# Expert stages as an engine loop over chunks of five batches, and a setup that waits for less

## The chip, the cores and the metric

The kernel runs on one core of one Trainium2 chip. The metric is the device time of one execution in microseconds (us). A core has five engines with a program each, tied together only by semaphores: TensorE (PE) multiplies, VectorE (DVE) and ScalarE (ACT) compute on SBUF and PSUM, GpSimd (POOL) computes on SBUF and issues indirect transfers, SyncE (SP) issues transfers.

## The reference

The input is x, 32 batches of 256 tokens with 128 channels, float32. Six layers follow, each a residual on x:

1. a feed-forward layer (128 to 512 to 128, gelu, weights turned to their sign times a mean),
2. a gated attention unit in groups of 32 tokens, with a relative position bias taken from a table of 32 buckets,
3. the same feed-forward layer again,
4. a mixture of experts: a router gives 8 logits a token, the best two are taken, a softmax over the two gives their weights; each expert is `(x W_fc) * (x W_gate)`, silu, times `W_proj`, hidden width 512. An expert takes at most 76 rows a batch (1.2 x 2 x 256 / 8); rows over that are dropped,
5. linear attention with 16 heads,
6. the mixture of experts again.

## The kernel before, in words

x stays in SBUF the whole time, as 64 tiles of 128 tokens, with 5 spare batches of zeros behind it (`X_TILES`, line 27). `program` (line 1707) runs `setup_stage` and then the six stages one after the other; a stage is a block in which every engine has a program, and the next block starts when all engines have ended theirs. Every stage but the expert stage is an engine loop already (`Fori`): the instructions of one or two batches stand once and the loop runs over them, with semaphore values counted from the loop's register (`Signal.at`, line 58).

**Setup** (lines 98 to 218). SP issues, in this order, the sign weights, x in four parts, the one-hot table of the position bias, all resident weights (line 141), and two transfers of zeros over the DRAM buffers `rows_in` and `rows_out` (line 147); then it waits for the weights. VectorE takes the statistics of the 64 tiles of x (line 208) and makes four constants once all weights are in (lines 211 to 215). TensorE first makes the position bias from the one-hot table (line 175, 32 products), then transposes the feed-forward weights (line 180).

**Expert stage** (`moe_stage`, line 1231), run twice. The rows of an expert over all batches are a column of 32 x 76 = 2432. They are cut in 7 chunks (`CHUNKS`, line 1208: 128, 256, 512, 512, 512, 384, 128 rows). A unit is one expert in one chunk, 56 in all; a unit has 4 slots. In a slot TensorE multiplies one quarter of the hidden width (`up`, line 1459: one product for `W_fc`, one for `W_gate`), ScalarE adds the bias of the first (line 1530) and VectorE multiplies the two (`multiply`, line 1625). Two PSUM banks alternate for each, so `up` of slot n waits for the product of slot n - 2. After the last slot of a unit TensorE transposes the rows of the next unit (line 1450) and makes the down-projection of the one before (`down`, line 1473), and VectorE adds its bias (`bias_out`, line 1636). SP loads the rows of two units ahead and stores the results.

Batches reach `rows_in` by routing: `normalise` (line 1574, VectorE), `transpose_x` (line 1416) and `router` (line 1427, TensorE), `choose` (line 1583, VectorE) one batch at a time; then, once for all batches of a chunk, `choose_masks` (line 1600), `count` (line 1435, TensorE) and `assign` (line 1612). GpSimd scatters the normalised rows with 4 indirect transfers a batch (line 1378). When a chunk's results are in `rows_out`, GpSimd gathers them, again 4 transfers a batch (line 1388), and VectorE adds them to x with their weights (`combine`, line 1645). The first chunk needs two batches. A table that is worked out in Python (`slots_of`, line 1310) says in which slot each of these steps stands; the whole stage is then written out without a loop. Each engine runs its list in order: what stands behind a waiting instruction waits too.

## Time and profile before

| | us |
|---|---|
| median of 3 runs (lowest to highest) | 2418.07 (2416.84 to 2420.27) |
| the profiled execution | 2414.44 |
| its span in the trace | 2412.6 |

| engine | busy us | share | instructions |
|---|---|---|---|
| TensorE, matmul | 2194.7 | 91% | 14962 |
| TensorE, weight load | 1731.9 | 72% | 14962 |
| VectorE | 1360.0 | 56% | 4148 |
| ScalarE | 1314.9 | 55% | 2617 |
| GpSimd | 557.5 | 23% | 586 |

Busy shares are means over stages with different limits. In the 40 slices of the span (60.3 us each) the page's row of DMA digits, in tenths, is `9600000000232322210000000000000012233233`: transfers fill the first slice and most of the second, and run at 2 or 3 tenths in the expert stages. The first feed-forward instruction starts at 67.4 us; the expert stages span about 550 to 1061 and 1898 to 2408 us. The granted TensorE clock is 0.97 of full speed on the mean. In the timelines a row with "x4" is four merged instructions; "[0.30 <-DVE ...]" is the idle time of the engine before it and what ended it. "SPq" is SP's queue of issues. A float32 product shows as two matmuls (x2).

### The profile page before, as it was taken

The page shows a single profiled execution, that of the slowest core. Times are in us where ns is not written, and L with a number is a line of the kernel's source. Part 1 is how long each engine was busy: PE and PEld are TensorE (multiplying, and loading weights), DVE is VectorE, ACT ScalarE, POOL GpSimd, SP SyncE. Part 2 cuts the span into 40 slices and gives each one's busy share as a digit, 9 for nine tenths or more (in the row PEclk, how much of TensorE's full clock was granted, in tenths as well). Part 3 has the DMA queues.
Part 4 walks back from the last instruction along what each step waited for, and adds up shares of the span by engine and source line. Part 5 has one row for each costly group of instructions (what it writes and reads, how often), then busy time and mean ns, then how long its engine had stood idle before and what let it go on. Part 6 is the DMA issues. An engine that isn't in the chain of part 4 may idle for free.

```text
span 2412.6 us, 46392 instructions
## 1 busy us (share of the span) xinstructions
PE 2194.7 (91%) x14962; PEld 1731.9 (72%) x14962; DVE 1360.0 (56%) x4148; ACT 1314.9 (55%) x2617; POOL 557.5 (23%) x586
## 2 busy tenths in 40 slices
PE   2797999895999999949999999999999589999996
PEld 2696999794866666737787787777877477666675
DVE  2686777674554544545655655556556365554554
ACT  0674555673554444536666666666666255444453
POOL 0001222002574642440000000000000165464344
PEclk9998999997999999979999999999999799999998
DMA  9600000000232322210000000000000012233233
GB/s 336 254 0 1 0 0 0 0 0 23 69 85 65 83 78 57 75 39 1 0 0 0 0 0 0 0 0 0 0 0 0 10 56 74 68 90 89 66 92 88
DMA packets 123296, 108.51 MB, mean 45 GB/s; under 512 B 14300, under 2 KB 102868, under 8 KB 122784
## 3 DMA queue, kind: packets, MB, share of 16 engines
q1 hardware_dynamic: 106816, 79.64, 10.7%
q0 software_dynamic: 16384, 27.68, 4.6%
q8 instruction: 49, 0.80, 0.1%
q14 instruction: 47, 0.39, 0.1%
HBM read 52.36 MB, written 60.82 MB: 47 GB/s over the span
## 4 chain that ended last, share of the span: by engine, by line
PE 46%; issue 5%; DVE 3%; POOL 1%; DMA 1%; ACT 0%; POOLq 0%; DVEq 0%; ACTq 0%; SPq 0%
PE lin_bank L884 9%; PE lin_bank L892 8%; PE lin_bank L954 5%; PE lin_bank L930 5%; PE moe_bank L1480 4%; PE moe_bank L1466 4%; PE moe_bank L1470 4%; PE lin_bank L917 3%; PE lin_bank L946 3%; POOL moe_landed L1394 1%; DVE lin_heads L1145 1%; POOL rows_in L1384 1%; PE moe_bank L1456 1%; PE moe_bank L1424 0%; DMA moe_landed<-rows_out,moe_take_at 0%
## 5 line engine op out<-in xcount | busy, mean ns | idle before, releaser
L1384 POOL DMA_INDIRECT rows_in<-moe_xn,moe_put_at x256 | 250.6, 979 | 1195.4 <-DVE moe_put_at L1620 1121.1
L1536 ACT ACTIVATE moe_fc<-moe_bank,all_b_fc 128x512 f32<-128x512 f32 (+3 forms) x448 | 245.8, 550 | 352.2 <-PE moe_bank L1466 313.2
L1632 DVE SCALAR_TENSOR_TENSOR moe_act<-moe_bank,all_b_moe_gate,moe_fc 128x512 f32<-128x512 f32 (+3 forms) x448 | 256.0, 576 | 260.0 <-PE moe_bank L1470 205.7
L1470 PE MATMUL moe_bank<-moe_rowsT,all_w_gate 128*128 128x512 f32 (+3 forms) x896 | 340.9, 463 | 7.7 <-DVE moe_act L1632 7.6
L1466 PE MATMUL moe_bank<-moe_rowsT,all_w_fc 128*128 128x512 f32 (+3 forms) x896 | 345.7, 468 | 2.2 <-ACT moe_rowsT L1528 2.1
L1394 POOL DMA_INDIRECT moe_landed<-rows_out,moe_take_at x256 | 256.8, 1003 | 267.5 <-issue 259.9
L1480 PE MATMUL moe_bank<-all_w_proj,moe_act 128*128 128x128 f32 x2432 | 290.9, 276 | 1.0 <-DVE moe_expert_out L1641 1.0
L1480 PEld LDWEIGHTS moe_bank<-all_w_proj,moe_act 128*128 128x128 f32 x2432 | 281.2, 192 | 1.6 <-ACT moe_act L1543 1.3
L1470 PEld LDWEIGHTS moe_bank<-moe_rowsT,all_w_gate 128*128 128x128 f32 x896 | 162.5, 193 | 124.9 <-issue 91.3
L1466 PEld LDWEIGHTS moe_bank<-moe_rowsT,all_w_fc 128*128 128x128 f32 x896 | 151.7, 194 | 67.2 <-issue 48.8
L930 PEld LDWEIGHTS lin_bank<-lin_kv,lin_qT 128*128 128x128 f32 x1024 | 149.3, 191 | 64.6 <-issue 60.9
L1024 ACT ACTIVATE lin_neg<-lin_bank 128x512 f32<-128x512 f32 x256 | 151.7, 593 | 77.3 <-PE lin_bank L892 65.4
L1543 ACT ACTIVATE moe_act<-moe_act 128x1024 f32<-128x1024 f32 (+3 forms) x224 | 174.9, 781 | 33.2 <-DVE moe_act L1632 32.7
L1641 DVE TENSOR_TENSOR moe_expert_out<-moe_bank,all_b_proj 128x512 f32<-128x512 f32 (+3 forms) x112 | 58.2, 519 | 193.0 <-PE moe_bank L1480 184.3
L1028 ACT ACTIVATE lin_neg<-lin_neg 128x512 f32<-128x512 f32 x256 | 156.7, 625 | 4.0
L930 PE MATMUL lin_bank<-lin_kv,lin_qT 128*128 128x130 f32 x1024 | 157.0, 275 | 0.9 <-DVE lin_heads L1145 0.4
L1054 ACT ACTIVATE lin_gate_tanh<-lin_bank,all_bg_half 128x256 f32<-128x256 f32 x256 | 107.0, 471 | 92.6 <-PE lin_bank L892 91.8
L439 ACT ACTIVATE ffn_hT<-ffn_bank,all_b,all_alpha 128x256 f32<-128x256 f32 x256 | 123.8, 564 | 15.4 <-PE ffn_bank L395 15.4
L884 PE MATMUL lin_bank<-all_wv,lin_xT 128*128 128x512 f32 x256 | 130.5, 593 | 1.8 <-DVE lin_k_feat L1125 1.8
L892 PE MATMUL lin_bank<-lin_xT,all_wq 128*128 128x256 f32 x512 | 131.1, 379 | 0.0
L884 PE MATMUL lin_bank<-all_wk,lin_xT 128*128 128x512 f32 x256 | 130.0, 611 | 0.5 <-ACT lin_xT L1020 0.5
L954 PEld LDWEIGHTS lin_bank<-all_wo,lin_gated 128*128 128x128 f32 x1024 | 125.8, 194 | 4.2 <-DVE lin_gated L1154 1.0
(206 smaller groups left out, 3695.0 us busy)
## 6 DMA issues: line engine op xcount, KB each, us to landing
moe_rows<-rows_in SPq DMA_DIRECT2D x48, 256.0 KB, 3.4
rows_out<-moe_expert_out SPq DMA_DIRECT2D x48, 256.0 KB, 2.5
rows_in<-all_zeros SPq DMA_DIRECT2D x1, 9728.0 KB, 41.8
rows_out<-all_zeros SPq DMA_DIRECT2D x1, 9728.0 KB, 67.3
rows_in<-moe_xn,moe_put_at POOLq DMA_INDIRECT x256
moe_landed<-rows_out,moe_take_at POOLq DMA_INDIRECT x256, 2.8
moe_rows<-rows_in SPq DMA_DIRECT2D x16, 192.0 KB, 2.8
rows_out<-moe_expert_out SPq DMA_DIRECT2D x16, 192.0 KB, 2.1
```

What stands on the lines that cost most here:

```text
L884: nc.tensor.matmul(bank[j][:, :], xT[:, t * P:(t + 1) * P], w[:, h * HU:(h + 1) * HU], start=True, stop=True).then_inc(done.sem, 1)
L892: last = nc.tensor.matmul(bank[j][:, i * SEQ:(i + 1) * SEQ], w[:, c * P:(c + 1) * P], xT[:, :], start=True, stop=True)
L930: last = nc.tensor.matmul(bank[4 + n % 2][:, i * 2 * DH1:(i + 1) * 2 * DH1], qT[:, p, t * P:(t + 1) * P], kv[:, p, :], start=True, stop=True)
L954: last = nc.tensor.matmul(bank[6][:, t * DIM:(t + 1) * DIM], gT[:, p, t * P:(t + 1) * P], k.wo[:, p, :], start=(p == 0), stop=(p == PAIRS ...
L1384: nc.gpsimd.indirect_dma_start(k.rows_in, bass.IndirectOffsetOnAxis(put_at[:, i, h:h + 1], 0), xn[:, b % XN, t, :], None, bounds_check=ROW ...
L1394: nc.gpsimd.indirect_dma_start(landed[:, b % LANDED, t, h, :], None, k.rows_out, bass.IndirectOffsetOnAxis(take_at[:, i, h:h + 1], 0), bou ...
L1466: nc.tensor.matmul(bank[FC + j % 2][:, 0:c.width], k.w_fc[:, e, j * P:(j + 1) * P], rowsT[:, i % 2, 0:c.width], start=True, stop=True).the ...
L1470: nc.tensor.matmul(bank[GATE + j % 2][:, 0:c.width], k.w_gate[:, e, j * P:(j + 1) * P], rowsT[:, i % 2, 0:c.width], start=True, stop=True) ...
L1480: last = nc.tensor.matmul(bank[OUT][:, j * DIM:(j + 1) * DIM], act_in[:, i % 2, h, j * P:(j + 1) * P], k.w_proj[:, e * MC + h, :], start=( ...
L1536: nc.scalar.activation(fc[:, j, 0:c.width], bank[FC + j % 2][:, 0:c.width], ACT.Identity, bias=k.b_fc[:, e * MC + j:e * MC + j + 1]).then_ ...
L1543: nc.scalar.activation(a, a, ACT.Silu).then_inc(act_sb, 1)
L1632: nc.vector.scalar_tensor_tensor(act_in[:, i % 2, j, 0:c.width], bank[GATE + j % 2][:, 0:c.width], k.b_moe_gate[:, e * MC + j:e * MC + j + ...
```

## The change

In setup the two zero transfers move from SP's queue there to SP's queue in the gated attention stage. Parts 3 and 4 of x are issued by ScalarE. The end of setup waits for the parameters of the first feed-forward stage alone; the rest is waited for inside that stage. The position bias is no longer made by TensorE from a one-hot table but by GpSimd, in the first feed-forward stage (`group_bias`), from a table of bucket numbers.

The expert stage becomes one `phase` for a chunk of five batches: 384 rows for each expert (380 used), 7 phases, the last with two batches and 152 columns. Phase 0 and the last one are written out, phases 1 to 5 are a loop of each engine. `rows_in` and `rows_out` grow to 8 x 384 rows an expert. Routing is done per batch, from `normalise` to `assign`: a phase routes five batches, which start in slots 0, 3, 8, 13 and 26, each step one slot later than the one before; where two steps share a slot, the earlier batch's comes first. Six batches are routed ahead of phase 0, and five must be scattered before it loads its first rows. Rows and results have 4 buffers instead of 2, the gathered rows 5 instead of 4, the normalised rows 5 instead of 14. SP loads three units ahead. The indices and weights of the chunk being gathered are copied to fixed places (`take_tables`) at each phase's start. After the last phase the three last batches of chunk 5 are combined, then the tables are copied, then the last two batches are gathered.

```diff
+                for i in range(2):
                     sp.dma_start(k.x[:, 16 * i:16 * i + 16, :], xv[:, 16 * i:16 * i + 16, :]).then_inc(x_in[i], 16)
-                sp.dma_start(onehot[:, :, :], d["bucket_onehot"]).then_inc(bias_in, 16)
-                sp.dma_start(rel[:, :], d["rel"]).then_inc(bias_in, 16)
-                sp.dma_start(k.pos_bias[:, :], d["off_block"]).then_inc(bias_in, 16)
-                for dst, src in k.resident + [(tri[:, :], d["tri"])]:
-                    sp.dma_start(dst, src).then_inc(rest_in, 16)
-                    n_rest[0] += 16
-
-                sp.wait_ge(zeros_set, 1)
-                for t in (k.rows_in, k.rows_out):
-                    rows = t.rearrange("(p n) d -> p (n d)", p=P).rearrange("p (m w) -> p m w", w=512)
-                    sp.dma_start(rows, k.zeros[:, None, :].broadcast_to([P, ROWS * DIM // P // 512, 512])).then_inc(k.zeroed, 16)
-                sp.wait_ge(rest_in, n_rest[0])
+                sp.dma_start(k.b1[:, :], d["b1"]).then_inc(b_in, 16)
+                sp.dma_start(k.b2[:, :], d["b2"]).then_inc(b_in, 16)
+                sp.dma_start(k.pos_bias[:, :], d["off_block"]).then_inc(k.rest_in, 16)
+                sp.dma_start(k.rel[:, :], d["rel"].rearrange("n o -> o n").broadcast_to([P, BUCKETS])).then_inc(k.rest_in, 16)
+                for dst, src in k.resident:
+                    sp.dma_start(dst, src).then_inc(k.rest_in, 16)
 
             @block.gpsimd
             def _(pool):
-                nc.gpsimd.memset(k.zeros[:, :], 0.0).then_inc(zeros_set, 1)
...
+                for i in range(2, 4):
+                    act.dma_start(k.x[:, 16 * i:16 * i + 16, :], xv[:, 16 * i:16 * i + 16, :]).then_inc(x_in[i], 16)
...
             @block.tensor
             def _(pe):
-                pe.wait_ge(bias_in, 48)
-                for i in range(GROUP):
-                    last = nc.tensor.matmul(bank[2][:, i:i + 1], onehot[:, i, :], rel[:, :], start=True, stop=True)
-                last.then_inc(bias_ps, 1)
...
-                dve.wait_ge(rest_in, n_rest[0])
-                nc.vector.tensor_copy(k.tri[:, :], tri[:, :]).then_inc(prepared, 1)
-                nc.vector.memset(k.ones[:, :], 1.0).then_inc(prepared, 1)
+                dve.wait_ge(b_in, 32)
                 nc.vector.tensor_scalar(k.b2_half[:, :], k.b2[:, :], 0.5, None, ALU.mult).then_inc(prepared, 1)
-                nc.vector.tensor_scalar(k.bg_half[:, :], k.bg[:, :], 0.5, None, ALU.mult).then_inc(prepared, 1)
-                dve.wait_ge(prepared, 8)
+                dve.wait_ge(prepared, 6)
...
+def group_bias(k, pool, step):
+
+    nc = k.nc
+    n = 0
+    pool.wait_ge(k.rest_in, k.rest_n)
+    nc.gpsimd.memset(k.bias_sum[:, :], 0.0).then_inc(step, 1)
+    for i in range(BUCKETS):
+        nc.gpsimd.tensor_scalar(k.bias_one[:, i % 2, :], k.buckets[:, :], float(i), k.rel[:, i:i + 1], ALU.is_equal, ALU.mult).then_inc(step, 1)
+        n += 2
+        pool.wait_ge(step, n)
+        nc.gpsimd.tensor_tensor(k.bias_sum[:, :], k.bias_sum[:, :], k.bias_one[:, i % 2, :], ALU.add).then_inc(step, 1)
...
+                if first:
+                    sp.wait_ge(k.rest_in, k.rest_n)
+
+            @block.gpsimd
+            def _(pool):
+                if first:
+                    group_bias(k, pool, bias_step)
...
+                if first:
+                    dve.wait_ge(k.rest_in, k.rest_n)
+                    nc.vector.tensor_copy(k.tri[:, :], k.tri_in[:, :]).then_inc(late, 1)
+                    nc.vector.memset(k.ones[:, :], 1.0).then_inc(late, 1)
+                    nc.vector.tensor_scalar(k.bg_half[:, :], k.bg[:, :], 0.5, None, ALU.mult).then_inc(late, 1)
+                    dve.wait_ge(late, 3)
...
+                for rows in (k.rows_in, k.rows_out):
+                    flat = rows.rearrange("(p n) d -> p (n d)", p=P).rearrange("p (m w) -> p m w", w=512)
+                    sp.dma_start(flat, k.zeros[:, None, :].broadcast_to([P, ROWS * DIM // P // 512, 512])).then_inc(k.zeroed, 16)
...
-CHUNKS = (128, 256, 512, 512, 512, 384, 128)
-ROUTE_IN = {0: ((1, 0, 2), (2, 14, 2)), **{c: ((c + 2, 2, 3),) for c in range(1, len(CHUNKS) - 2)}}
-COMBINE_IN = {1: (29, 1), 2: (14, 2), 3: (12, 2), 4: (12, 2), 5: (7, 3), 6: (17, 8)}
-EXPERT_ROWS = BATCHES * CAP
...
-
-
-class Chunk:
-
...
+LINKS = 6
+ROUTE_SLOTS = (0, 3, 8, 13, 26)
+COMBINE_SLOTS = (17, 20, 24, 27, 30)
+LAST_COMBINES = (20, 27)
+POOL_ORDER = (("scatter", 0), ("scatter", 1), ("scatter", 2), ("kept", 0), ("gather", 0), ("scatter", 3), ("gather", 1),
+              ("scatter", 4), ("gather", 2), ("gather", 3), ("gather", 4))
 
...
+    for i, first in enumerate(ROUTE_SLOTS):
+        for lag, what in enumerate(("norm", "transpose", "router", "mask", "count", "assign")):
+            route_at.setdefault(first + lag, []).append((what, i))
...
+                def load(c, i):
+                    e, ahead = i % EXPERTS, i // EXPERTS
+                    blocks = BLOCKS if ahead else blocks_of(c)
                     if e == 0:
-                        sp.wait_ge(scattered[c.n % 2], scattered_at(c.n))
-                    if i >= 2:
-                        sp.wait_ge(rowsT_ps, i - 1)
-                    sp.dma_start(rows[:, i % 2, 0:c.blocks, :],
-                                 src[e, c.first:c.first + c.width, :].rearrange("(j p) d -> p j d", p=P)).then_inc(loaded[i % 2], 16)
...
+                        for j in range(SET):
+                            sp.wait_ge(scattered[j], moved_batches(c + ahead))
+                            hold_wait()
+                    sp.wait_ge(rowsT_ps.sem, rowsT_ps.at(c, j=i - DEEP))
+                    hold_wait()
+                    sp.dma_start(rows[:, i % DEEP, 0:blocks, :],
+                                 chunk_rows(src, e, c + ahead, blocks)).then_inc(loaded[i % DEEP], 16)
+
+                def keep(c, i):
+                    e, before = i % EXPERTS, int(i < 0)
+                    blocks = BLOCKS if before else blocks_of(c)
+                    sp.wait_ge(down_sb.sem, down_sb.at(c, j=i))
+                    hold_wait()
+                    sp.dma_start(chunk_rows(dst, e, c - before, blocks),
+                                 expert_out[:, i % DEEP, 0:blocks, :]).then_inc(kept[i % DEEP], 16)
...
+                def phase(c):
+                    for i in range(EXPERTS):
+                        if i + 3 < EXPERTS or not (isinstance(c, int) and c == LAST):
+                            load(c, i + 3)
+                        if i or not (isinstance(c, int) and c == 0):
+                            keep(c, i - 1)
+                    if out is not None and not (isinstance(c, int) and c in (0, LAST)):
+                        store(c, 1)
...
+                    load(0, i)
+                phase(0)
+                with sp.Fori(1, LAST) as c:
+                    phase(c)
+                phase(LAST)
...
+                def rows_kept(c, before=1):
+                    for i in range(DEEP):
+                        pool.wait_ge(kept[i], moved_rows(c, EXPERTS - DEEP + i) - before * PER_BUFFER)
+                        hold_wait()
+                    pool.wait_ge(taken.sem, taken.at(c, lag=-before))
+                    hold_wait()
+
+                def phase(c, scatters=True):
+                    order = POOL_ORDER if scatters else [w for w in POOL_ORDER if w[0] == "gather"]
+                    for what, j in order:
+                        if what == "scatter":
+                            scatter(c, SET + j)
+                        if what == "kept":
+                            rows_kept(c)
+                        if what == "gather":
+                            gather(c, j)
...
+                for j in range(2 * SET):
+                    scatter(0, j)
+                with pool.Fori(1, LAST) as c:
+                    phase(c)
+                rows_kept(LAST)
+                for j in range(SET):
+                    gather(LAST, j)
+                rows_kept(LAST, before=0)
+                for j in range(LAST_SET):
+                    gather(LAST, j, before=0)
...
+                def count(c, i):
+                    pe.wait_ge(mask_sb.sem, mask_sb.at(c, j=item(i)))
+                    if not (isinstance(c, int) and c < 0 and i < 0):
+                        pe.wait_ge(routed.sem, routed.at(c, j=item(i) - 1))
...
+                def phase(c, routing=True):
+                    for s in range(SLOTS_PER):
+                        e = s // MC
+                        up(c, e, s % MC)
+                        if routing:
+                            for what, i in route_at.get(s, ()):
+                                if what == "router":
+                                    router(c, i)
+                                if what == "transpose":
+                                    transpose_x(c, i)
+                                if what == "count":
+                                    count(c, i)
                         if s % MC == MC - 1:
-                            if i + 1 < UNITS:
-                                transpose_rows(i + 1)
-                            if i:
-                                down(i - 1)
-                down(UNITS - 1)
+                            if e + 1 < EXPERTS or not (isinstance(c, int) and c == LAST):
+                                transpose_rows(c, e + 1)
+                            if e or not (isinstance(c, int) and c == 0):
+                                down(c, e - 1)
+
...
+                transpose_rows(0, 0)
+                phase(0)
+                with pe.Fori(1, LAST) as c:
+                    phase(c)
+                phase(LAST, routing=False)
+                down(LAST, EXPERTS - 1)
...
+                def normalise(c, i):
+                    j = place(i)
+                    if not (isinstance(c, int) and c < 0 and i < SET - 1):
+                        dve.wait_ge(scattered[j], moved_batches(c + (1 if j == 0 else 0)))
+                    for t in range(TILES):
...
+                def choose(c, i):
+                    if not (isinstance(c, int) and c < 0 and i < 0):
+                        dve.wait_ge(shared.sem, shared.at(c, j=item(i) - 1))
+                    dve.wait_ge(logits_ps.sem, logits_ps.at(c, j=item(i)))
...
+                            last.then_inc(half_sum.sem, 1)
+                            dve.wait_ge(half_sum.sem, half_sum.at(c, j=j - before * SET))
+                    last.then_inc(combined.sem, 1)
+                    dve.wait_ge(combined.sem, combined.at(c, j=j - before * SET))
+                    for t in range(TILES):
+                        at = x_tile(c, j - before * SET, t)
+                        nc.vector.bn_stats(k.stats[:, at, :], k.x[:, at, :])
+
+                def phase(c, routing=True, combines=COMBINE_SLOTS):
+                    if not (isinstance(c, int) and c == 0):
+                        take_tables(c)
+                    for s in range(SLOTS_PER):
+                        e = s // MC
+                        multiply(c, e, s % MC)
+                        if routing:
+                            for what, i in route_at.get(s, ()):
+                                if what == "norm":
+                                    normalise(c, i)
+                                if what == "router":
+                                    choose(c, i)
+                                if what == "mask":
+                                    choose_masks(c, i)
+                                if what == "assign":
+                                    assign(c, i)
+                        if s in combines:
+                            combine(c, combines.index(s))
+                        if s % MC == MC - 1 and (e or not (isinstance(c, int) and c == 0)):
+                            bias_out(c, e - 1)
+
+                normalise(-1, -1)
+                for i in range(-1, SET):
+                    if i + 1 < SET:
+                        normalise(-1, i + 1)
+                    choose(-1, i)
+                    choose_masks(-1, i)
+                    assign(-1, i)
+                phase(0, combines=[])
+                with dve.Fori(1, LAST) as c:
+                    phase(c)
+                phase(LAST, routing=False, combines=LAST_COMBINES)
+                bias_out(LAST, EXPERTS - 1)
+                for j in range(len(LAST_COMBINES), SET):
+                    combine(LAST, j)
+                dve.wait_ge(combined.sem, combined.at(LAST, j=-1))
+                take_tables(LAST, before=0)
+                for j in range(LAST_SET):
+                    combine(LAST, j, before=0)
+                dve.wait_ge(combined.sem, combined.at(LAST, j=LAST_SET - 1))
+                nc.vector.memset(k.flag[:, :], 0.0).then_inc(taken.sem, 1)
+                dve.wait_ge(taken.sem, taken.at(LAST, j=2))
```

## Rows read from the trace of the kernel before

**Rows 1.** Windows view, the first 60 us: busy time, clock, DMA share, GB/s

```profile
0.00:60.00 60.00, 15.71 (x72) 15.29 (x72) 17.94 (x77) 4.25 (x9) 1.11 (x6) 1.00 0.99 336
```

**Rows 2.** Timeline of the setup: start us, us, engine, line, operation

```profile
2.38 10.31 SPq L136 DMA_DIRECT2D all_x<-in_x  x4
21.18 3.19 DVE L208 BATCH_NORM_STATS2 all_stats<-all_x 128x6 f32<-128x128 f32 x16 [1.35 <-DMA all_x<-in_x]
23.80 13.81 PE L175 MATMUL setup_bank<-setup_rel,setup_bucket_onehot 32*128 32x1 f32 x64 [23.80 <-DMA all_pos_bias<-in_off_block]
31.89 0.49 SPq L141 DMA_DIRECT2D setup_tri<-in_tri  x1
33.13 33.43 SPq L147 DMA_DIRECT2D rows_out<-all_zeros  x1
67.44 0.29 DVE L255 TENSOR_TENSOR ffn_mean<-all_stats 128x74 f32<-128x74 f32 x1 [16.91 <-remote]
```

**Rows 3.** Waits of SP: us in total, times, longest

```profile
SPq L320 <- PEq L320: 245.5, 2, 122.7
```

**Rows 4.** Timeline of the first expert stage's start

```profile
553.86 1.12 DVE L283 TENSOR_SCALAR moe_xn<-all_x,moe_mean,moe_rstd 128x128 f32<-128x128 f32 x4
556.73 0.17 DVE L1591 TENSOR_TENSOR moe_logits<-moe_bank,all_b_router 128x16 f32<-128x16 f32 x1 [1.75 <-PE moe_bank L1431]
559.61 0.23 DVE L1615 TENSOR_TENSOR moe_masked<-moe_bank,moe_mask 128x64 f32<-128x64 f32 x1 [0.56 <-PE moe_bank L1447]
560.55 0.16 DVE L1623 TENSOR_SCALAR moe_prob<-moe_tanh_gap 128x4 f32<-128x4 f32 x1
561.53 1.23 POOL L1384 DMA_INDIRECT rows_in<-moe_xn,moe_put_at  x1 [135.54 <-DVE moe_put_at L1620]
570.73 0.97 POOL L1384 DMA_INDIRECT rows_in<-moe_xn,moe_put_at  x1 [0.30 <-issue]
574.76 0.47 PE L1456 MATMUL moe_bank<-all_ident,moe_rows 128*128 128x128 f32 x1 [15.19 <-DMA moe_rows<-rows_in]
```

**Rows 5.** Windows of its seven chunks (0, 4, 5, 6 and the sum)

```profile
574.80:617.40 42.60, 35.77 (x314) 31.72 (x314) 27.08 (x150) 23.42 (x68) 16.73 (x17) 0.94 0.14 40
852.50:940.50 88.00, 88.00 (x431) 56.87 (x430) 42.82 (x102) 43.03 (x59) 31.91 (x32) 1.00 0.26 70
940.50:1010.00 69.50, 67.47 (x362) 49.62 (x361) 35.02 (x82) 34.81 (x57) 28.16 (x28) 1.00 0.27 71
1010.00:1043.30 33.30, 31.19 (x249) 28.93 (x247) 17.61 (x55) 19.89 (x58) 16.79 (x17) 1.00 0.27 68
sum 468.50, PE 454.12 PEld 329.70 DVE 243.95 ACT 238.20 POOL 234.62; mean PE 64.87 PEld 47.10 DVE 34.85 ACT 34.03 POOL 33.52
```

**Rows 6.** Timeline of a 384-column unit with a combine

```profile
2327.63 0.81 PE L1466 MATMUL moe_bank<-moe_rowsT,all_w_fc 128*128 128x384 f32 x2
2329.22 0.62 DVE L1632 SCALAR_TENSOR_TENSOR moe_act<-moe_bank,all_b_moe_gate,moe_fc 128x384 f32<-128x384 f32 x1 [0.83 <-PE moe_bank L1470]
2329.76 1.25 DVE L1650 SCALAR_TENSOR_TENSOR all_x<-moe_landed,moe_prob,all_x 128x128 f32<-128x128 f32 x4
2331.45 1.12 DVE L1632 SCALAR_TENSOR_TENSOR moe_act<-moe_bank,all_b_moe_gate,moe_fc 128x384 f32<-128x384 f32 x2
2335.86 0.81 PE L1466 MATMUL moe_bank<-moe_rowsT,all_w_fc 128*128 128x384 f32 x2
```

**Rows 7.** Timeline of a 256-column unit, the wait of TensorE in it

```profile
624.06 0.44 PE L1424 MATMUL moe_bank<-all_ident,moe_xn 128*128 128x128 f32 x2 [0.30 <-DVE moe_xn L283]
```

**Rows 8.** Timeline of the first expert stage's end

```profile
1056.76 1.00 POOL L1394 DMA_INDIRECT moe_landed<-rows_out,moe_take_at  x1 [0.31 <-issue]
1059.56 1.27 DVE L1650 SCALAR_TENSOR_TENSOR all_x<-moe_landed,moe_prob,all_x 128x128 f32<-128x128 f32 x4 [3.64 <-DMA moe_landed<-rows_out,moe_take_at]
```

**Rows 9.** The attention loop: window of 780 us; VectorE's wait on itself

```profile
1100.00:1880.00 780.00, 778.03 (x5984) 614.02 (x5984) 447.48 (x1254) 503.04 (x1013) 0.00 (x0) 1.00 0.00 0
...
DVE all_stats L295 <- DVE all_x L1160: 4.8, 31, 0.2
```

692 lines of the change are left out of this document (311 added, 381 removed).

## The prediction

> **What bounds the kernel now.** I read the page first: TensorE busy in 91% of the span, DMA small except at the start, and the chain of waits made mostly of TensorE pieces. So I asked stage by stage where TensorE is not the limit. Setup: the first 60 us are a DMA stretch [rows 1]. The expert stages: one timeline of their start, a table of windows by chunk, timelines of single units, and one of their end [rows 4 to 8]. The two expert stages are near copies (first matmul of the first at 574.8 us, its seven chunks 468.5 us), so I work out one and double it.
>
> **Part 1, setup.** The first feed-forward instruction waits until 67.44 [rows 2] for SP alone: x has landed by 21.18, the last normal weight is issued at 31.89, and then the second zero transfer holds SP's queue from 33.13 to 66.56. TensorE also spends 23.8 to 37.6 on the 64 one-hot matmuls. The change takes the zero transfers, those matmuls and the wait for all weights out. What is late next:
> - SP: 3 issues to 2.2, two x issues at 10.31/4 = 2.6 each, then 32 small ones (4 plus 28 residents) at about 0.48 (0.49 in the row): 2.2 + 5.2 + 15.4 = 23.
> - VectorE: four groups of statistics at 3.19. The last group of x landed at 21.18 [rows 2] with one queue feeding; the DMA share is 0.99 [rows 1], so a second queue (ACT's) brings no bytes sooner, it changes their order: if the two share evenly, groups 1 and 3 arrive near 12 and groups 2 and 4 near 20. VectorE takes them in order, so 20 + 3 x 3.19 = 29.6. If order is kept it ends at 24.4, as now.
> I take 29.6, plus the 0.9 from SP's end to the first instruction (66.56 to 67.44): 30.4 instead of 67.4, **-37 us**; bounds -42 (24.4) and -31 (weights contend with x for another 6 us).
> The work moved behind: the relative bias is now 69 small GpSimd instructions in the first feed-forward stage, hidden by its 122.7 us on TensorE; three constants at its end, 0.4 on VectorE, not hidden: **+0.5**. The zero transfers (now 12.6 MB each, 384 x 8 rows an expert instead of 2432) go on SP in the gated-attention stage. Nothing there uses DMA. Their cover is 236 us against about 100 (today's two start at 32.4 and are done before 120, where the page's DMA digit is 0); and they cost the engines nothing, since today the first feed-forward stage runs with them in flight and takes 122.7, as the second does without them [rows 3].
>
> **Part 2, start of an expert stage, +14.8 each.** Today two batches are routed in one set: first indices at about 560.5, GpSimd scatters 8 times, 1.28 apart after the first (561.53 to 571.71), first row transpose at 574.76, 3.05 after the last scatter [rows 4]. The new chunk 0 waits for five batches: 20 scatters. One batch is routed a little sooner (selection 556.73 to 557.58, masks 0.5, count, assignment from 559.61 in 1.10 with its last row at 560.55): first scatter near 560.8. Each later batch costs a chain of 0.85 + 0.5 + 0.4 + 1.1 + 0.5 = 3.4, less than the 5.1 of its four scatters, so GpSimd sets the pace: 560.8 + 25.5 = 586.3, + 3.05 = 589.5, against 574.75.
>
> **Part 3, the stretch from there to the last matmul, 468.5 now [rows 5].** Pure TensorE time. A three-block unit takes 8.17 (2327.63 to 2335.86, here 8.23) [rows 6]; in proportion a block is 2.72. A routed batch adds 0.92 (chunk 4 in the fifth window: 88.0 - 8 x 4 x 2.72 = 0.96, with one batch in it). After: 48 units at 8.17 = 392.2; the last chunk, 152 columns: 8 matmuls at 0.645 x 152/384 = 0.255, two transposes 0.22, 16 down-projections at 0.112 = 4.05 a unit, 32.4, and 2 for its latencies, as the 128-column unit runs at 3.06 instead of 2.72 (the 33.3 us of the last window hold two wider down-projections as well); 30 batches routed inside the six full chunks (five of the rows are the spare tiles: batches up to 35 are run through) = 27.6. Sum 454. The narrow chunk 0 (42.6 us for 21.8 of blocks, and 10 routed batches) goes, so with no new wait the stretch is **14 shorter**.
>
> New waits, from the order of the slots. In a slot that TensorE begins at u, the product on VectorE starts at u + 1.59 and takes 0.62 (2327.63, 2329.22); TensorE is through the next slot at u + 2.58 [rows 6]. A normalise behind the product ends at about u + 2.7, so its transpose costs 0.15; a 256-column chunk shows this wait today, 0.30 idle before a transpose [rows 7]. The normalise is 0.56 (1.12 for two batches) [rows 4]. The change puts the assignment of the batch before (1.0 to 1.3) in front of the normalise in slots 8 and 13: the transposes of slots 9 and 14 then come at u + 3.9, **1.3 lost each**. In slot 5 the assignment (1.1 plus waits) is followed by the next selection (0.85 plus waits); product 6 ends at u + 5.0, masks at 5.6, and TensorE asks for them (count, slot 7) at u + 2 x 1.29 + 0.45 + 1.29 = 4.3: **1.3 lost**. Three small cases at 0.15, and combines in slots 20 and 24: today 1.69 behind a product (2329.76 to 2331.45) costs 0.06; its two self-waits against registers instead of constants make it 0.2. Sum about 4.7 a chunk; I take 4.3, since product and normalise overlap by 0.07 each: six chunks, +26. A self-wait against a register costs about 0.15 [rows 9], and sits in these numbers. GpSimd has 20 scatters and 20 gathers in about 74 us: 51.6, and the order leaves each gather about a slot before its combine; SP has 16 issues. Both hidden; if one is late, combine waits and 1 to 2 us a chunk come on top. Loop edges: 1 in all by [rows 9]. Stretch: 454 + 26 + 1 = 481, **+12.5** (481 - 468.5); bounds -14 (no stall) and +22 (5.3 a chunk, plus 2 a chunk).
>
> The page shows the attention stage as a loop of 31 rounds with TensorE busy without a gap at the edge; its waits of VectorE on itself are all of 0.15 [rows 9]. The Trainium skill, "Runtime: NRT & Kernel Launch", section Instruction fetch mechanics, says that a taken branch to a target outside the two-page window stalls on a fetch, and so prefers unrolled code. The expert loop's body is longer than any now, so that trace doesn't refute it.
>
> **Part 4, end of an expert stage, +3 each.** Now: last matmul ends 1043.3, gathers follow each other every 1.30 to 1057.8, the last combine starts 1059.56 [rows 8], all over at 1061.4: 18.1. After: three combines of chunk 5 wait behind the last bias (5.7), then VectorE copies the tables (0.4), and only then GpSimd may start the last 8 gathers (10.4), 1.6 to land, 1.8 to combine: 0.7 + 5.7 + 0.4 + 0.7 + 10.4 + 1.4 + 1.8 = 21.1.
>
> **Sum.** -37 + 0.5 + 2 x (14.8 + 12.5 + 3) = +24.1. The profiled execution took 2414.4 (span 2412.6): 2438.5. The median shown is 3.6 above it: **2442**.
>
> **Rivals.** Changes within 5 us (0.2%) can't be told from none.
> - *Balanced pipeline, faster.* VectorE's lag is absorbed (stretch -14 to -6): -37 + 0.5 + 2 x (17.8 - 12) = -25, some 2393. For: at 384 columns VectorE idles 35.02 busy in 69.5 us, and a combine every third slot costs 0.06 [rows 5, 6]. Against: a transpose asks for its own batch within one slot, which two slots of buffering don't help, and rows 7 show it. Decides at about 1.9 of stall a chunk: below it the kernel gets faster.
> - *Cancelled.* Stalls near 2 a chunk: stretch 0, -37 + 0.5 + 35.6 = -1: 2417.
> - *The loop's edge is dear.* Each of 10 back edges (5 a stage) stops TensorE for about a small transfer, some 2 us (3.05 from scatter's end to transpose holds two of them): +20 on the forecast, 2462. For: the long body. Against: rows 9's loop.
> - *Setup doesn't shrink,* because x on two queues or the weights delay it: at -31 only 6 more; in the ranges.
>
> **Chances.** Forecast 0.50, dear edge 0.10, cancelled 0.13, faster 0.27. Slower 0.60, same 0.13, faster 0.27. The likeliest case's own range is 2424 to 2458; for 8 in 10 I go to 2390 (a tenth below: the no-stall bound is 2389) and 2466.
>
> **What would show it.** First feed-forward instruction near 30; first row transpose about 36 after the norm's start, not 21; TensorE waiting for L283's successor twice a chunk and for the mask once, 1.3 each; full chunks near 74 us apart; 18 to 21 us from last matmul to the stage's last combine. Wrong if chunks run at 70 or less, or if a gap of 1 us or more stands at every back edge.

## The result: 2529 us, slower by 110

After: 2528.96 us (median of 8 runs, 2525.7 to 2531.9). Before, beside it: 2418.77 (2416.8 to 2420.6). Ratio 1.0456, 95% interval 1.0444 to 1.0467. Forecast 2442, range 2390 to 2466: wrong in size, and outside the range.

The profile page of the kernel after, its first rows and the two queues that carry instructions (packets, MB, share):

```profile
span 2525.1 us, 51601 instructions
PE 2238.7 (89%) x15148; PEld 1762.5 (70%) x15148; DVE 1463.2 (58%) x4886; ACT 1328.1 (53%) x2681; POOL 608.5 (24%) x679
q14 instruction: 75, 0.61, 0.1%
q8 instruction: 25, 0.41, 0.1%
```

Where the 112.5 us between the two spans (2525.1 and 2412.6) lie. In each trace I read the start of the stage's first statistics, the first row transpose, the end of the last matmul and the start of the next stage:

| part | before | after | change | forecast |
|---|---|---|---|---|
| to the first expert stage | 549.8 | 513.5 | -36.4 | -36.5 |
| start of expert stage, first / second | 24.9 / 24.7 | 40.2 / 39.9 | +15.3 / +15.1 | +14.8 each |
| stretch, first / second | 468.5 / 469.0 | 518.3 / 529.7 | **+49.8 / +60.7** | +12.5 each |
| end, first / second | 22.3 / 22.3 | 26.1 / 25.9 | +3.8 / +3.6 | +3 each |
| attention stage between | 831.0 | 831.5 | +0.5 | 0 |

Every part but one came out within 1 us. The stretch holds the miss. The setup of after (timeline; it answers to [rows 2]): the last input part that VectorE has to wait for has landed at 19.98, the statistics run through from there, and the first feed-forward instruction starts at 32.25 instead of 67.44. It waits for SyncE, which issues its last constant from 31.17 to 31.62, not for VectorE, done at 29.5. SyncE is late because the first small transfer behind its two input parts holds the queue for 7.02 us (first row). That is the 1.9 us between 30.4 forecast and 32.25.

```profile
8.93 7.02 SPq L130 DMA_DIRECT2D all_b<-in_b  x1
19.98 9.38 DVE L188 BATCH_NORM_STATS2 all_stats<-all_x 128x6 f32<-128x128 f32 x48 [0.76 <-DMA all_x<-in_x]
31.17 0.45 SPq L135 DMA_DIRECT2D all_tri_in<-in_tri  x1
32.25 0.29 DVE L232 TENSOR_TENSOR ffn_mean<-all_stats 128x74 f32<-128x74 f32 x1 [2.77 <-remote]
```

The first expert stage of after, windows view from one row transpose of expert 0 to the next: start, chunks 0 to 5, last chunk (it answers to [rows 5]; busy time by engine, then PEclk, DMA share, GB/s):

```profile
513.45:553.68 40.23, 11.38 (x79) 9.13 (x79) 19.93 (x132) 5.80 (x15) 22.63 (x23) 0.50 0.11 34
553.68:625.71 72.03, 68.02 (x362) 47.10 (x363) 33.51 (x130) 36.86 (x66) 16.52 (x17) 0.97 0.19 54
625.71:701.60 75.89, 71.44 (x410) 51.26 (x409) 44.86 (x169) 36.60 (x67) 39.84 (x40) 1.00 0.27 72
701.60:782.90 81.30, 73.11 (x410) 52.27 (x409) 45.85 (x173) 36.67 (x67) 39.86 (x40) 0.98 0.25 67
782.90:864.10 81.20, 73.09 (x410) 52.27 (x409) 45.85 (x173) 36.65 (x67) 39.85 (x40) 0.98 0.24 66
1028.11:1072.00 43.89, 42.07 (x322) 37.70 (x320) 21.69 (x67) 22.56 (x58) 20.17 (x20) 1.00 0.30 76
```

Chunk 0, outside the loop, takes 72.0, the loop's first round 75.9, each later one 81 to 82 (83 to 85 in the second expert stage). The instructions of a round are the same, 172 profiled ones of VectorE (the rows' 169 and 173 come from where TensorE's transposes cut the windows); what differs is whether VectorE has just jumped back. At such a jump, VectorE's timeline, first expert stage:

```profile
704.82 0.56 DVE L1696 TENSOR_TENSOR moe_expert_out<-moe_bank,all_b_proj 128x384 f32<-128x384 f32 x1 [0.50 <-PE moe_bank L1519]
708.01 0.18 DVE L1703 COPY moe_take_now<-moe_take_at 128x20 uint32 x1 [2.62 <-issue]
708.43 0.62 DVE L1686 SCALAR_TENSOR_TENSOR moe_act<-moe_bank,all_b_moe_gate,moe_fc 128x384 f32<-128x384 f32 x1
710.74 0.61 DVE L1636 TENSOR_SCALAR moe_xn<-all_x,moe_mean,moe_rstd 128x128 f32 x2 [1.69 <-issue]
```

and TensorE's beside it:

```profile
706.56 0.81 PE L1509 MATMUL moe_bank<-moe_rowsT,all_w_gate 128*128 128x384 f32 x2
711.48 0.56 PE L1467 MATMUL moe_bank<-all_ident,moe_xn 128*128 128x128 f32 x2 [4.11 <-DVE moe_xn L1636]
711.83 1.49 PE L1506 MATMUL moe_bank<-moe_rowsT,all_w_fc 128*128 128x384 f32 x2
713.11 1.49 PE L1509 MATMUL moe_bank<-moe_rowsT,all_w_gate 128*128 128x384 f32 x2
719.46 0.81 PE L1506 MATMUL moe_bank<-moe_rowsT,all_w_fc 128*128 128x384 f32 x2
```

"Issue" means that nothing in the profile holds VectorE: inputs there, buffers free, no instruction. It stands still twice, 2.62 and 1.69. TensorE, which jumped back about then without a gap, runs dry for 4.11 behind the normalised tile, and its next products take 1.49 instead of 0.81: the granted clock is 0.53 there, near the 1.2 GHz level, and 1.00 on either side.

```profile
700.00:707.00 7.00, 7.00 (x47) 5.33 (x46) 4.37 (x17) 3.62 (x8) 1.74 (x2) 1.00 0.10 28
711.40:715.00 3.60, 3.52 (x10) 2.32 (x10) 0.77 (x2) 1.69 (x3) 0.00 (x0) 0.53 0.00 0
719.40:722.00 2.60, 2.60 (x19) 1.71 (x18) 1.18 (x2) 1.04 (x3) 0.00 (x0) 1.00 0.20 56
```

In the second expert stage the second stall is longer and comes earlier, and TensorE waits 6.59:

```profile
2208.61 0.18 DVE L1703 COPY moe_take_now<-moe_take_at 128x20 uint32 x1 [2.55 <-issue]
2213.09 0.18 DVE L1704 COPY moe_prob_now<-moe_prob 128x20 f32 x1 [4.31 <-issue]
2214.64 0.69 PE L1467 MATMUL moe_bank<-all_ident,moe_xn 128*128 128x128 f32 x2 [6.59 <-DVE moe_xn L1636]
```

VectorE's waits over the whole run give the count (us in total, times, longest): 8 first stalls for 4 back edges in each of two stages, 4 second stalls of either kind.

```profile
DVE moe_take_now L1703 <- issue: 20.9, 8, 2.8
DVE moe_prob_now L1704 <- issue: 17.1, 4, 4.4
DVE moe_xn L1636 <- issue: 6.6, 4, 1.7
```

The instruction packets say what VectorE stands still for. At each of the 8 edges a packet of 8 KB starts on queue q14 2.0 to 2.1 us before the first instruction behind the jump, and another 1.8 to 1.9 us before the instruction that ends the second stall (at 706.0 and 708.9 for the edge shown). With VectorE's loop written out (run 1 below) q14 carries 47 packets in place of 75, about 2 a chunk in place of 5. So I read both stalls as waits for code.

### The profile page after: what moved, and what is told of

It is laid out like the page before. It is cut to its first block and busy times, and to the rows that moved or that the text cites. A ratio compares the mean times of both kernels' runs of the same rounds, so it can differ in the third digit from the quotient of the medians.

```text
span 2525.1 us, 51601 instructions
## 1 busy us (share of the span) xinstructions
PE 2238.7 (89%) x15148; PEld 1762.5 (70%) x15148; DVE 1463.2 (58%) x4886; ACT 1328.1 (53%) x2681; POOL 608.5 (24%) x679
## 3 DMA queue, kind: packets, MB, share of 16 engines
q1 hardware_dynamic: 113376, 84.78, 10.7%
## 5 line engine op out<-in xcount | busy, mean ns | idle before, releaser
L1583 ACT ACTIVATE moe_fc<-moe_bank,all_b_fc 128x384 f32<-128x384 f32 (+1 forms) x448 | 247.5, 552 | 374.3 <-PE moe_bank L1506 351.7
L1686 DVE SCALAR_TENSOR_TENSOR moe_act<-moe_bank,all_b_moe_gate,moe_fc 128x384 f32<-128x384 f32 (+1 forms) x448 | 258.1, 580 | 245.2 <-ACT moe_fc L1583 125.9
L1506 PE MATMUL moe_bank<-moe_rowsT,all_w_fc 128*128 128x384 f32 (+1 forms) x896 | 356.8, 481 | 3.0 <-ACT moe_rowsT L1576 3.0
L1509 PE MATMUL moe_bank<-moe_rowsT,all_w_gate 128*128 128x384 f32 (+1 forms) x896 | 348.3, 471 | 7.1 <-DVE moe_act L1686 7.1
L1519 PE MATMUL moe_bank<-all_w_proj,moe_act 128*128 128x128 f32 (+1 forms) x2560 | 305.8, 275 | 1.2 <-DVE moe_expert_out L1696 1.2
L1519 PEld LDWEIGHTS moe_bank<-all_w_proj,moe_act 128*128 128x128 f32 (+1 forms) x2560 | 292.3, 187 | 4.2 <-issue 1.7
L1424 POOL DMA_INDIRECT moe_landed<-rows_out,moe_take_now x256 | 258.3, 1009 | 134.0 <-issue 76.5
L1589 ACT ACTIVATE moe_act<-moe_act 128x768 f32<-128x768 f32 (+1 forms) x224 | 176.1, 786 | 39.5 <-DVE moe_act L1686 39.3
L1696 DVE TENSOR_TENSOR moe_expert_out<-moe_bank,all_b_proj 128x384 f32<-128x384 f32 (+1 forms) x112 | 60.2, 538 | 166.8 <-PE moe_bank L1519 166.7
L1154 DVE TENSOR_SCALAR lin_den<-lin_bank 128x4 f32<-128x4 f32 x256 | 40.2, 157 | 156.4 <-PE lin_bank L944 156.3
```

Source lines behind the costliest of these rows:

```text
L1424: nc.gpsimd.indirect_dma_start(landed[:, j, t, h, :], None, k.rows_out, bass.IndirectOffsetOnAxis(take_now[:, j * TILES + t, h:h + 1], 0), ...
L1506: nc.tensor.matmul(bank[FC + j % 2][:, 0:w], k.w_fc[:, e, j * P:(j + 1) * P], rowsT[:, e % 2, 0:w], start=True, stop=True).then_inc(fc_ps. ...
L1509: nc.tensor.matmul(bank[GATE + j % 2][:, 0:w], k.w_gate[:, e, j * P:(j + 1) * P], rowsT[:, e % 2, 0:w], start=True, stop=True).then_inc(ga ...
L1519: last = nc.tensor.matmul(bank[OUT][0:n, j * DIM:(j + 1) * DIM], act_in[:, e % 2, h, lo:lo + n], k.w_proj[:, e * MC + h, :], start=(h == 0 ...
L1583: nc.scalar.activation(fc[:, j, 0:w], bank[FC + j % 2][:, 0:w], ACT.Identity, bias=k.b_fc[:, e * MC + j:e * MC + j + 1]).then_inc(fc_sb.se ...
L1589: nc.scalar.activation(a, a, ACT.Silu).then_inc(act_sb.sem, 1)
```

## The experiments

A "unit" below is the time from one expert's first row transpose to the next one's. Ratios are to the kernel before, with 95% intervals. "Written out" means `for c in range(1, LAST)` in the source, without a loop on the chip.

**1 to 3. Whose loop costs.**

```diff
-                with dve.Fori(1, LAST) as c:
+                for c in range(1, LAST):
                     phase(c)
```

The first run does this on VectorE alone, the second on the other four engines alone, the third on all five.

> The kernel after, with VectorE's loop over the middle chunks of both expert stages written out in Python; the other four engines keep their loops. Theory A (each of the 8 back edges stalls VectorE for 2.6 + 1.7 to 4.3 us before it can issue the next chunk's first instructions, TensorE then waits for the normalised tile and runs at its lower clock for some us: 5.3 to 6 us an edge in the first expert stage, about 8.6 to 9 in the second, some 57 us in all): 2529 - 57 = 2472 us, first unit of a chunk about 9.5 us instead of 14.8 to 18.4. Rival B (the edges of all engines cost together, VectorE's is only the one that shows): under 20 us less, above 2509. Rival C (the per-batch order of the routing, not the loop, is the excess): within 5 us of 2529.

> The kernel after, with the expert loops of TensorE, ScalarE, GpSimd and SyncE written out in Python; VectorE alone keeps its loop. Theory A (VectorE's back edge alone): within 6 us of the kernel after, 2523 to 2535. Rival B (all engines' edges together): 20 to 57 us less, 2472 to 2509.

> The kernel after with no loop in the expert stages, every engine's seven chunks written out. Theory A: the same as with VectorE's alone written out, 2472 us within 5. Rival B: 10 us or more below that. What then stays over the kernel before (2418.8) is the per-batch order: 2472 + 35 of setup - 2418.8 = 88 us by the kernel after's own rows (two starts of +15, last chunks, ends, routing stalls).

Measured: 2455.96 (1.0158, 1.0141 to 1.0175), 2526.57 (1.0446, 1.0428 to 1.0463) and 2451.97 (1.0138, 1.0121 to 1.0155). VectorE's loop alone costs 73.0 us; the other four together cost 2.4, or 4.0 with VectorE's gone, both no more than the scatter of single runs (6.2 us from lowest to highest for the kernel after, 6.5 for run 1). Theory A holds, rivals B and C fall. Its size was 57 expected against 73, so runs 1 and 3 missed their 2472 by 16 and 20. (Run 3 lies more than 10 us below 2472, as its rival B had it, but only 4.0 below run 1, which is what that rival was about.) Summed over the eight chunks behind a back edge, the first unit is 58.8 longer than without a loop (15.15 on average in the first stage and 17.87 in the second, against 9.16). The other 14 are spread over the ten loop chunks: second to fourth unit 10.24, 10.36, 10.53 in the loop, 10.01, 10.05, 10.16 without. The first round of the loop, which no jump precedes, is longer by the same amount (75.9 against 74.2). That this is addresses and waits going through registers is argued from the edit, not shown by itself. TensorE had 410 matmuls and 409 weight loads a round against VectorE's 172 profiled instructions and jumped for nothing. The 16 KB packets on q8 show no fetch in its loop: there are 25 in all, none between 701.7 and 1044.3 us, and 51 once the other four engines are written out. The Trainium skill, "Runtime: NRT & Kernel Launch", section Instruction fetch mechanics, gives TensorE four times the instruction memory of most engines; that fits these packets, which don't show the memory itself.

**4. The setup alone**: the kernel before with the new setup, gau stage's zeroing and late constants, its own expert stages.

> The kernel before, its expert stages untouched, with the setup part of the change alone (constants loaded last and waited for in the first feed-forward stage, two of four input loads issued by ScalarE, the group bias on GpSimd, row tensors zeroed in the gau stage). The prediction's term: 35 to 37 us less, 2382 to 2384. Rival: part of the 35 us seen in the kernel after comes back where the experts' row tensors are smaller or other stages wait for late constants, above 2390.

Measured: 2382.65 (0.9847, 0.983 to 0.9863), 36.1 under the kernel before. The term is right and independent of the rest. This is the fastest version of this study.

**5. Fewer edges, a longer body**, on VectorE alone:

```diff
-                with dve.Fori(1, LAST) as c:
-                    phase(c)
+                phase(1)
+                with dve.Fori(2, LAST - 1, 2) as c:
+                    phase(c)
+                    phase(c + 1)
```

> The kernel after, VectorE alone changed: chunk 1 peeled too, and its loop runs over chunks 2 to 5 with two chunks in a round, so 2 back edges in place of 8 and a body twice as long. Theory A, cost by the back edge: the written-out run took away 73 us, 8 edges and 10 chunks that address by registers; by the units those are about 7.1 an edge and 1.6 a chunk, so 2 edges and 8 chunks leave 14 + 13 = 27 over 2456: 2483 us. Rival B, cost by the length of code run through in a loop (a body twice as long is fetched anew all through): above 2505.

Measured: 2474.6 (1.0231, 1.0214 to 1.0248). The length of the body isn't what costs; the jump is. But the run came out 8 us under the expected 2483, because the two edges left cost less: units of 11.35 and 11.66. Only the first stall is there (waits, longest column again; timeline at the edge):

```profile
DVE moe_take_now L1703 <- issue: 5.4, 2, 2.8
```

```profile
861.37 0.43 PE L1467 MATMUL moe_bank<-all_ident,moe_xn 128*128 128x128 f32 x2 [2.30 <-DVE moe_xn L1636]
861.63 0.81 PE L1506 MATMUL moe_bank<-moe_rowsT,all_w_fc 128*128 128x384 f32 x2
```

TensorE waits 2.30 (2.60 at the other edge) and stays at full clock. So an edge is of two parts, a first stall that is always there and a second that here is not; the next four runs ask what the second is.

**6 to 9. Where the loop's code lies.** The first pair put 24 and 6 empty instructions on VectorE ahead of chunk 0:

> The kernel after with its loops, and 24 empty instructions on VectorE ahead of chunk 0 of each expert stage, which move its loop 24 instructions on in the code (48 in the second stage). Theory D (the second stall after a back edge, 1.7 us before the first normalise in the first expert stage and 4.3 us before the second table copy in the second, is a fetch of the next piece of code, and comes because a boundary of the fetched pieces lies a few instructions behind the loop's start): moved past that boundary only the stall of 2.6 us is left, TensorE waits 2.3 as in the run with two chunks a round and does not fall to its lower clock; 8 edges at about 2.4 in place of 7.1: 2491 us within 6. Rival E (the second stall comes with the loop itself, wherever its code lies): 2525 to 2531.

> The same with 6 empty instructions instead of 24 (12 by the second stage). Theory D: in the second stage, whose boundary is within about 4 instructions of the loop's start, the second stall goes; in the first it stays or moves to an earlier instruction than the normalise (up to the 4.3 us kind), so the two stages change places: second stage about 25 less, first 0 to 13 more: 2500 to 2517 us. Rival E: 2525 to 2531.

Measured: 2529.17 and 2526.86, with the stalls of the kernel after to 0.1 us. Nothing follows for theory D: both traces count the same 51601 instructions, and VectorE's built program is that of the kernel after, byte for byte: the empty ones aren't in it. These are two more runs of the kernel after, and both expectations for theory D went untested. The second pair used real instructions, 24 and 46 of them:

```diff
+                for i in range(24):
+                    nc.vector.memset(filler[:, i:i + 1], 0.0)
                 phase(0, combines=[])
```

> The kernel after with its loops, and 24 real instructions (memsets of one column of a spare tile, 0.06 us each) on VectorE ahead of chunk 0 of each expert stage; its loop then lies 24 instructions later in the first expert stage and 48 later in the second. Theory D (the second stall after a back edge is the fetch of a further piece of code, and hangs on where the loop's start lies in the pieces): the stalls behind the edges change their place and size in at least one stage, and where only the first of 2.6 us is left, the chunk's first unit takes 11.5 instead of 14.8 to 18.4; if in both, 2491 us. Rival E (the second stall comes with the loop wherever its code lies): units as in the kernel after, 14.8 and 16.9 to 18.4, 2527 to 2533.

> The same with 46 real instructions (92 by the second stage). Theory D: yet another place of the stalls; with the run of 24 beside it, the first units of a chunk in the two stages take at least two different lengths over the two runs, between 11.5 and 18.4. Rival E: as in the kernel after, 2527 to 2535.

Measured: 2496.57 (1.0327, 1.0307 to 1.0348) and 2493.26 (1.0316, 1.0292 to 1.034). Adding 48 or 92 useless instructions to the program makes it 32.4 and 35.7 us faster. The second stalls are gone in both stages; waits of the run with 24, and the edge in the run with 46 (VectorE, then TensorE):

```profile
DVE moe_take_now L1704 <- issue: 22.2, 8, 3.0
DVE moe_xn L1637 <- issue: 2.4, 5, 0.5
```

```profile
707.70 0.18 DVE L1704 COPY moe_take_now<-moe_take_at 128x20 uint32 x1 [2.65 <-issue]
708.64 0.59 DVE L1637 TENSOR_SCALAR moe_xn<-all_x,moe_mean,moe_rstd 128x128 f32 x2
709.37 0.43 PE L1468 MATMUL moe_bank<-all_ident,moe_xn 128*128 128x128 f32 x2 [2.33 <-DVE moe_xn L1637]
709.63 0.81 PE L1507 MATMUL moe_bank<-moe_rowsT,all_w_fc 128*128 128x384 f32 x2
```

Rival E falls: the second stall hangs on where the code lies. Packets come at about the same times behind these edges, but no instruction waits for the second. (The spare tile that the memsets write also shifts the buffers behind it; no run separates that, but the packets speak for the code.)

Not every edge stays at full clock, though. First units of a chunk take 11.3 to 11.8 at thirteen of the sixteen edges and 12.9 to 13.4 at three. There the granted clock falls to 0.50 for about 3 us, behind waits no longer than the others, as here in the run with 46:

```profile
943.78 0.69 PE L1468 MATMUL moe_bank<-all_ident,moe_xn 128*128 128x128 f32 x2 [2.23 <-DVE moe_xn L1637]
944.26 1.49 PE L1507 MATMUL moe_bank<-moe_rowsT,all_w_fc 128*128 128x384 f32 x2
```

With the mean price of an edge from these units (2.8 in the run with 24, 2.5 in the run with 46, 2.3 with two chunks a round) and 1.8 a chunk for the loop itself (76.0 against 74.2), everything closes: 2456 + 8 x 2.8 + 10 x 1.8 = 2496.4, measured 2496.6; 2456 + 8 x 2.5 + 18 = 2494.0, measured 2493.3; for two chunks a round, 2456 + 2 x 2.3 + 8 x 1.8 = 2475.0, measured 2474.6. What was not settled is the rule for the place: only the second pair moved it, and neither brought the second stall back. The second expectation of that pair (at least two lengths by place) was a miss: both places were good.

**10 to 14. Shared slots**, all engines written out (base 2451.97).

```diff
-                            for what, i in route_at.get(s, ()):
+                            for what, i in sorted(route_at.get(s, ()), key=lambda w: w[0] != "norm"):
```

> All engines written out (2452.0), and in slots where a normalise shares its slot with another batch's step (3, 8, 13) VectorE does the normalise first. The prediction's step: the transposes of slots 9 and 14 lose 1.3 us each behind the assignment. If right: up to 2 x 1.3 less in each of 12 full chunks, some given back to what now comes 0.56 later: 2420 to 2436. Rival: these transposes wait for the product in any order, within 5 us of 2452.

Measured 2433.26 (1.006, 1.0043 to 1.0077), 18.7 less. Third and fourth unit go from 10.05 and 10.16 to 9.12 and 9.24, 1.85 a chunk where 2.6 was forecast for slots 9 and 14; the second stays at 10.0, the count of slot 7.

```diff
-ROUTE_SLOTS = (0, 3, 8, 13, 26)
+ROUTE_SLOTS = (0, 6, 12, 18, 26)
```

> All engines written out, first slots of the five batches 0, 6, 12, 18, 26 in place of 0, 3, 8, 13, 26, so that no two batches have steps in one slot, GpSimd's order shifted with them. The prediction's step: 4.3 us of stalls a chunk from shared slots, three of 1.3: up to 3.9 less in each of 12 chunks, 47 us: 2405 to 2415. Rival: a scatter or gather that comes later now is late for its load or its combine, 1 to 2 us a chunk back: 2420 to 2435; or the stalls are elsewhere, 2450.

This run also reorders GpSimd's scatters and gathers to fit. A miss: 2463.85 (1.0179, 1.0162 to 1.0196), 11.9 more. The first four units came to 9.1, but the fifth and sixth rose from 8.54 and 8.24 to 10.83 and 10.35: the later batches now stand in the same slots as the combines of 17 and 20, which I take for the cause. Next, slots `(0, 4, 8, 12, 26)`, where each normalise has the slot of the count before it:

> All engines written out, first slots 0, 4, 8, 12, 26: a batch's normalise falls in the slot of the count before it, where VectorE has no routing step, and no slot has two steps on VectorE (slot 17 has one beside a combine). The prediction's step (4.3 us of stalls a chunk from shared slots): the 3.9 of slots 7, 9 and 14 go in 12 chunks, 2405 us within 5, units at 9.1 where a batch is routed. The spread slots missed because batches then met combines in slots 17, 20 and 24; here only one does. Rival: the count's wait for the masks stays (unit of slots 4 to 7 at 10.0 even with the normalise first): 2420 to 2433.

Measured 2444.22 (1.0106, 1.0089 to 1.0123): above both the 2405 and the rival's 2420 to 2433. The units are at 9.1 as expected, but the combine of slot 24 waits for its rows, because GpSimd scatters the fifth batch first (seventh unit 10.7 to 11.8, was 9.0 to 9.4):

```profile
833.22 1.26 DVE L1712 SCALAR_TENSOR_TENSOR all_x<-moe_landed,moe_prob_now,all_x 128x128 f32<-128x128 f32 x4 [2.69 <-DMA moe_landed<-rows_out,moe_take_now]
```

So the next run puts the third gather ahead of that scatter:

```diff
-              ("scatter", 4), ("gather", 2), ("gather", 3), ("gather", 4))
+              ("gather", 2), ("scatter", 4), ("gather", 3), ("gather", 4))
```

> All engines written out, first slots 0, 4, 8, 12, 26, and GpSimd's third gather ahead of the fifth scatter: in the run before, the units of routed slots went to 9.1 as the prediction has it, but the combine in slot 24 waited 2.7 us for its gathered rows (unit 10.7 to 11.8 instead of 9.05). With the gather first: chunks of 71.1 instead of 74.1, 12 of them: 2452 - 36 = 2416 us within 5. Rival: GpSimd's 40 transfers cannot be placed without one late (then the combine in slot 27 or the first load is late instead): 2425 or more.

Measured 2416.89 (0.9993, 0.9983 to 1.0003), chunks of 70.9 to 72.1. Run 13 and 2451.97 differ by 35 us: the second to fourth unit of a chunk go from 10.0, 10.05 and 10.16 to 9.1 each. These are the stalls that the prediction counted (4.3 x 12 = 52 by its own estimate, of which slots 7, 9 and 14 were 47). With loops kept, the by-four slots and the 24 empty (that is, absent) instructions:

> The kernel after with its loops, the 24 empty instructions and the first slots 0, 4, 8, 12, 26 together. Theory D and the shared slots both right and independent: 2529 - 38 - 47 = 2444 us within 8, still over the kernel before by 25. If the edge's stall eats what the slots give (TensorE waits for the normalise either way): 2460 to 2485.

Measured 2491.3 (1.03, 1.0283 to 1.0317). It held no padding either, so it tests only the slots under a loop: 37.7 less than the kernel after, although the late gather was still in it; theory D has no test here.

**15. GpSimd's pace at the start**: of the first five batches the second share's rows are not scattered, all engines written out.

> All engines written out; of the first five batches of each expert stage the second share's rows are not scattered (10 of 20 scatters left out, so that output differs). The prediction's step: the start is set by GpSimd's 5.1 us a batch, the routing chain takes 3.4. If right, the chain takes over: 4 x 1.6 + 2.6 = 9 less a stage, 18 in all: 2434 us. Rival: the routing chain or the landing of the rows already sets the start: under 6 us less, above 2446.

Measured 2436.13 (1.0067, 1.0051 to 1.0084), 15.8 less where 18 was forecast. GpSimd with all scatters (run 3), second and third row, and with half, first to third:

```profile
525.70 0.99 POOL L1415 DMA_INDIRECT rows_in<-moe_xn,moe_put_at  x1 [0.30 <-issue]
526.99 0.97 POOL L1415 DMA_INDIRECT rows_in<-moe_xn,moe_put_at  x1 [0.30 <-issue]
```

```profile
527.29 1.24 POOL L1415 DMA_INDIRECT rows_in<-moe_xn,moe_put_at  x1 [134.82 <-DVE moe_put_at L1674]
528.83 0.99 POOL L1415 DMA_INDIRECT rows_in<-moe_xn,moe_put_at  x1 [0.30 <-issue]
531.60 0.97 POOL L1415 DMA_INDIRECT rows_in<-moe_xn,moe_put_at  x1 [1.78 <-DVE moe_put_at L1674]
```

With all of them GpSimd never waits, 1.28 a scatter, 5.1 a batch; with half it waits for the routing, which comes every 3.4 from the second batch on. The start is bound as forecast.

## Why the prediction was wrong

- **Setup**, -37 + 0.5: right in size, -36.4 in the trace, -36.1 alone, and partly by luck. VectorE ended at 29.5, as worked out (29.6). But SyncE, forecast to end at 23, ended at 31.6 and was the last: its sum priced every small transfer at 0.48, and the one behind the input parts held the queue for 7.02. That error of 8.6 cost only 1.9, because VectorE, at 29.5, was only 2.1 ahead of SyncE.
- **Start**, +14.8 each: right, +15.3 and +15.1, and for the reason given (run 15). From the first normalise, as [rows 4] has it, the first row transpose comes after 36.2, not 20.9.
- **Pure time and stalls of the stretch**: nearly right. With everything written out the stretch is 486.4 (553.7 to 1040.1) against 480 forecast without edges. A full chunk from the second on takes 74.1 there, forecast 392.2/6 + 27.6/6 + 4.3 = 74.3. The missing 6 lies at the two ends. Each window from transpose to transpose holds the last two down-projections of the chunk before it (2.7 each when wide). So the last chunk should have come to 34.4 + 5.4 = 39.8 and took 43.9, as its narrow units take 4.54, not 4.05; and chunk 0 should have come to 74.3 - 5.4 = 68.9 and took 72.0. The stall term of 4.3 was real: runs 10 to 14 took 35 us of it away. Its split was off, 0.9 a shared slot instead of 1.3. The upper bound was summed wrongly: 5.3 and 2 a chunk in six chunks make +30.5, not +22. The measured +49.8 and +60.7 lie beyond either.
- **Loop edges, "1 in all by [rows 9]"**: this is the step that failed. It read the attention loop's edges and carried them over. The runs show 73 us: 8 jumps of VectorE at 2.3 to 2.8 each for a stall of 2.6 to 3.0, another 4 to 5 each on average for the second stall and the lower clock that mostly goes with it (32 to 36 us, the two padded runs), and 1.8 a chunk for the loop itself. The prediction itself said that the trace of the shorter loop did not refute the rule, gave the dear edge a chance of 0.10, and put it on TensorE at 2 us and 10 edges (five rounds a stage jump back four times, so there are 8). The mechanism of that rival happened, on another engine: TensorE stood still because VectorE did, 2.30 of VectorE's 2.62 where there was one stall (run 5), and 4.11 where there were two. A gap of 1 us or more at every back edge was among its own signs of being wrong, and that is what the trace shows. The Trainium skill, "Runtime: NRT & Kernel Launch", section Instruction fetch mechanics, says that a taken branch whose target is outside the two-page window stalls on a fetch; the trace agrees, with a packet of code 2.0 us before the first instruction and a stall of 2.6. Whether the target lay outside such a window no run here shows.
- **End**, +3 each: +3.8 and +3.6, near but not by its own sum. From the last matmul to the stage's last statistics it grew by 1.9 in the first stage (18.1 to 20.0), where 21.1 was forecast; the other 1.9 is the hand-over to the next stage (6.1 from there to its first statistics, 4.2 before), which was not counted.

The sum with the measured edges in place of 1: 2438.5 + 73 - 2, + 12 for what was missing in the two stretches and + 2 for starts and ends, is 2523.5, beside the 2526.9 of the profiled execution; 3 us stay open.

## What to carry to other kernels

Cost a loop's back edge for each engine by itself, by what that engine's instruction stream does there, and not by another loop's edge with a shorter body; look for "issue" idle behind the branch, on the engine that others wait for. Where the bound engine has only a slot or two of slack, write the loop out on the engine that feeds it: on one engine that was 73 of 77 us. And a change that holds two parts should be timed as two: the half worth 36 us was hidden in a kernel that lost 110.

## What was not expected of the hardware

- A back edge of VectorE's loop of 172 profiled instructions stalls it 2.55 to 3.0 us in every run that keeps the loop, with a packet of 8 KB on q14 2.0 to 2.4 us before the first instruction behind it; leaving the loop costs nothing, as the first copy behind the loop shows (0.5 after the start of the bias before it, no idle):

```profile
1031.32 0.56 DVE L1696 TENSOR_TENSOR moe_expert_out<-moe_bank,all_b_proj 128x384 f32<-128x384 f32 x1 [0.50 <-PE moe_bank L1519]
1031.79 0.17 DVE L1703 COPY moe_take_now<-moe_take_at 128x20 uint32<-128x20 uint32 x1
```

- A second stall of 1.7 or 4.3 us comes or goes with the place of the loop in the code: 24 more instructions ahead of it in each expert stage were worth 32 us. A change that only adds instructions upstream of a loop can move the time by more than it costs.
- How long TensorE waited does not alone say whether its clock falls. Behind all 8 waits of 4.0 to 6.7 us in the kernel after it did (granted clock 0.50, the 1.2 GHz level); behind the 18 of 2.2 to 2.7 us in runs 5, 8 and 9 it did three times (one of 2.23), and a wait of 3.76 in run 2 was not followed by it.
- Empty instructions may not be in the built program at all, as in runs 6, 7 and 14: look at the instruction count before reading such a run.
